# A recommendation tower with three pairwise-interaction layers: which products GpSimd makes, and who stores the gathered rows

## The chip, the cores and the metric

The kernel runs on one core of a Trainium2 chip. The metric is the device time of one execution in microseconds (us); before the change the median of three runs is 334.32 us (334.31 to 336.39). The engines are called as in the profile: PE is TensorE, DVE is VectorE, ACT is ScalarE, POOL is GpSimd, SP is SyncE.

## The reference

512 samples look up one row of 16 numbers in each of 32 tables; that gives `x0` of shape (512, 32, 16). Three layers follow, each with

```
xk = relu(einsum('bmd,bhd,mhk->bkd', x0, xk, W))      # k = 64 outputs
out = sum(xk, axis=2)                                  # over the 16 numbers
```

where `h` is 32 in the first layer (there xk is x0 itself) and 64 in the second and third. The three sums (192 numbers for each sample) and 16 numbers of context go through two dense layers with bias and relu (512, then 256 wide) and a last one to a single number. Everything is in 32-bit floats.

## The kernel before, in words

The samples are cut into 17 **parts**: parts 0 and 1 hold 16 samples, parts 2 to 16 hold 32 (`SIZES`, `C`). The layers are numbered 0, 1, 2; a **stage** (layer, part) is one layer of one part. A column of a tile is one (sample, number) pair, so a full part is 512 columns wide and a half part 256.

A stage of layer 1 or 2 has 2048 rows of products x0[m] * xk[h], which stand in 16 tiles of 128 rows, in four **groups** g0 to g3 of four tiles. A group is one multiplication of 128x2048 elements (xk repeated four times, times four tiles of `wide`), and then 16 matmul instructions' worth of work on PE (four tiles, two column halves, two records for each in 32-bit floats). Layer 0 uses symmetry: it has one group of four tiles and one tile of squares that ACT makes.

Where xk comes from: PE accumulates a stage in a bank of `ps_y`. ACT reads it through relu and writes it to PSUM (`ps_x1` after layer 0, `ps_x2` after layer 1), which is what DVE multiplies; for GpSimd, which multiplies from SBUF, ACT writes a second copy (`x1_copy`, `x2_copy`) with four more instructions; and it writes `both` (layers 0 and 1) or `x3` (layer 2), from which DVE makes the sums over 16 numbers (L325, L335, L338).

Most products are DVE's (L359), into five slots of `z`. GpSimd makes 27 of them (L302), into the two slots of `z_own`: product number n of GpSimd waits until PE has used number n-2. `on_pool` says which: before the change g3 of layer 1, g3 of layer 2 except in the parts of `PLAIN` (3, 5, 7, 9, 11), and g2 of layer 2 in the parts of `LATE` (14, 15); never in parts 0 and 1.

The order of the work is fixed by `TURNS`. A **turn** n (one for each part) is: stage (1, n), stage (0, n+1), stage (2, n-1). DVE, PE and ACT all go by it. So what layer 0 of a part gives is needed by layer 1 of that part one stage later, and what layer 1 gives is needed a whole turn later. In the turns 8 to 12 and 14 to 16 small pieces of the dense layers stand between stages (`MLP_AFTER`, on PE L497 to L508, with their relus on ACT at L419).

How `wide` comes about: GpSimd gathers table rows with indirect DMAs (L286, 128 in all, one column of indices each), a fixed number of them in each turn, on top of 16 at the start. When a part's rows are in SBUF they are written to DRAM (`park`, L238, twice in a row), and read back in two forms: `base` (L248, once into each of four partitions) and four loads for `wide` (L260, 1 MB each for a full part), each row group shifted by one row. There are three slots of `wide`; the load of group g of part p waits until the products of layer 2 of part p-3 that read the same bytes are made. All of this is on SP's queue, in the order park(p+1), load_base(p+1), load_wide(p+1). `load_base` waits until the park has landed. ACT turns `base` into `ps_x0` and into squares (`copy_base`).

At the start PE runs `SPARE_FIRST` pairs of matmuls whose result nobody reads (L522), from the moment the first rows are parked.

Of the kernel before, what the change touches and what calls it, by code (L numbers as in the profile page):

```python
# [11 lines left out]
B, F, D, K = 512, 32, 16, 64  # L12
P = 128
# [6 lines left out]
PARTS = len(SIZES)  # L20
# [6 lines left out]
def width(part):  # L27

    return C * SIZES[part] * D
# [22 lines left out]

SPARE_FIRST, SPARE, SPARE_END = 12, {0: 5, 2: 4}, 3

# [21 lines left out]
def on_pool(layer, part, g):  # L76
    if part in NONE:
        return False
    if layer == 1:
        return g == 3  # L80
    if layer == 2:
        return (g == 3 and part not in PLAIN) or (g == 2 and part in LATE)
    return False

# [26 lines left out]
def copies(part):  # L111

    return sum(n not in NONE for n in range(part + 1))
# [28 lines left out]
def build(nc, ins, out):  # L142
    rows = nc.dram_tensor("x0_rows", (PARTS, 2 * F * PW), F32, kind="Internal").ap()

    with ExitStack() as ctx:
        def sb(name, shape, dt=F32):
            return ctx.enter_context(nc.sbuf_tensor(name, shape, dt))
# [4 lines left out]
        def sem(name):  # L152
            return ctx.enter_context(nc.semaphore(name))
# [9 lines left out]
        z_own = sb("z_own", [P, OWN_SLOTS, 4, PW])  # L163
        x1_copy = sb("x1_copy", [P, PW])
        x2_copy = [sb(f"x2_copy{s}", [P, PW]) for s in range(2)]
# [44 lines left out]
        x2_ready = sem("x2_ready")  # L210
        x1_copied = sem("x1_copied")
        x2_copied = sem("x2_copied")
# [19 lines left out]
        def _(sp):  # L232
            sp.dma_start(ids[:], ins["ids"]).then_inc(ids_in, 16)

            def park(part):
                sp.wait_ge(rows_in[part], 16 * SIZES[part])
                run = SIZES[part] * D
                sp.dma_start(bass.AP(rows.tensor, part * 2 * F * PW, [[run, P], [F * width(part), 2], [1, run]]),  # L238
                             x0[:, BEGIN[part] * D:BEGIN[part + 1] * D].unsqueeze(1).broadcast_to([P, 2, run])
                             ).then_inc(rows_parked[part], 16)  # L240

# [22 lines left out]

            park(0)
            load_base(0)
            for part in range(PARTS):
                load_wide(part)
                if part < LAST:
                    park(part + 1)  # L270
                    load_base(part + 1)

# [5 lines left out]
        def _(pool):  # L278
# [11 lines left out]
            def multiply(layer, part, g):  # L290
                n = POOL_PRODUCTS.index((layer, part, g))
                if n >= OWN_SLOTS:
                    pool.wait_ge(z_used, consumed(POOL_PRODUCTS[n - OWN_SLOTS]))
                pool.wait_ge(wide_in[part % WIDE_SLOTS][g], 16 * (part // WIDE_SLOTS + 1))
                if layer == 1:
                    pool.wait_ge(x1_copied, 4 * copies(part))
                    one = x1_copy
                else:
                    pool.wait_ge(x2_copied, 4 * copies(part))
                    one = x2_copy[part % 2]  # L300
                pw = width(part)
                nc.gpsimd.tensor_tensor(z_own[:, n % OWN_SLOTS, :, 0:pw],  # L302
                                        one[:, 0:pw].unsqueeze(1).broadcast_to([P, 4, pw]),
                                        by_tile(tiles(part, 4 * g, 4 * g + 4), part), ALU.mult).then_inc(z_pool, 1)
# [65 lines left out]
        def _(act):  # L370
# [4 lines left out]
            def load_small_layers():  # L375
# [7 lines left out]
                act.dma_start(pooled2[K:K + NCTX], ins["context"]).then_inc(top_in, 16)  # L383

            def copy_base(part):
                pw = width(part)
                act.wait_ge(base_in[part % 2], 16 * (part // 2 + 1))
                if part > 0:
                    act.wait_ge(z_vector, vector_done(0, part - 1))
                nc.scalar.activation(ps_x0[:, 0:pw], base[part % 2][:, 0:pw], ACT.Copy).then_inc(x0_ready, 1)  # L390
                if part > 0:
                    act.wait_ge(z_used, consumed((0, part - 1, 1)))
                nc.scalar.activation(z_square[:, 0:pw], base[part % 2][:, 0:pw], ACT.Square).then_inc(square_ready, 1)  # L393
# [27 lines left out]

            low, high = slice(0, K), slice(K, P)
            copy_base(0)
            for turn, its in enumerate(TURNS):
                for layer, part in its:
# [3 lines left out]
                    if layer == 0:  # L429
# [3 lines left out]
                        relu(ps_x1, high, bank, half, x1_ready)  # L433
                        if part > 0 and pool_done(1, part - 1) > 0:
                            act.wait_ge(z_pool, pool_done(1, part - 1))
                        if part not in NONE:
                            relu(x1_copy, low, bank, half, x1_copied)
                            relu(x1_copy, high, bank, half, x1_copied)
                        if part > 1:
                            act.wait_ge(reduced01, part - 1)  # L440
                        relu(both[part % 2], low, bank, half, both_ready)
                    elif layer == 1:
# [6 lines left out]
                        if part not in NONE:  # L449
                            relu(x2_copy[part % 2], low, bank, half, x2_copied)  # L450
                            relu(x2_copy[part % 2], high, bank, half, x2_copied)
                        relu(both[part % 2], high, bank, half, both_ready)
                    else:
                        j = next(j for j, parts in enumerate(SUMS3) if part in parts)
# [181 lines left out]
```

## Time and profile before

| | |
|---|---|
| median of the runs (lowest, highest) | 334.32 us (334.31, 336.39) |
| the profiled execution, its own time | 337.51 us |
| its span, first to last instruction | 335.3 us |
| PE busy | 301.6 us, 90% |
| DVE busy | 275.6 us, 82% |
| POOL busy | 245.3 us, 73% |
| ACT busy | 160.1 us, 48% |
| 126 products on DVE, mean of one | 2130 ns |
| 27 products on POOL, mean of one | 4565 ns |
| 60 copies x1_copy and 60 copies x2_copy on ACT, mean of one | 379 ns |
| DMA, mean over the span | 231 GB/s, 77.31 MB |

Busy shares are means over the whole span; which engine the others wait for differs between the ramp (up to some 100 us), the middle and the end. The profiled execution is 3.19 us above the median of the timed ones.

### The profile page before, as it was taken

The page shows a single profiled execution, that of the slowest core. Times are in us where ns is not written, and L with a number is a line of the kernel's source. Part 1 is how long each engine was busy: PE and PEld are TensorE (multiplying, and loading weights), DVE is VectorE, ACT ScalarE, POOL GpSimd, SP SyncE. Part 2 cuts the span into 40 slices and gives each one's busy share as a digit, 9 for nine tenths or more (in the row PEclk, how much of TensorE's full clock was granted, in tenths as well). Part 3 has the DMA queues.
Part 4 walks back from the last instruction along what each step waited for, and adds up shares of the span by engine and source line. Part 5 has one row for each costly group of instructions (what it writes and reads, how often), then busy time and mean ns, then how long its engine had stood idle before and what let it go on. Part 6 is the DMA issues. An engine that isn't in the chain of part 4 may idle for free.

```text
span 335.3 us, 6610 instructions
## 1 busy us (share of the span) xinstructions
PE 301.6 (90%) x2720; PEld 198.4 (59%) x2720; DVE 275.6 (82%) x155; ACT 160.1 (48%) x426; POOL 245.3 (73%) x160
## 2 busy tenths in 40 slices
PE   0597598789998999899999999999999989999997
PEld 0375374655665666566665666566656666656665
DVE  0045785989999999999999999999999988849630
ACT  1024351637364474637473738283837474281403
POOL 4777778489979897688788884888786817538930
PEclk9999989799999999999999999999999999999999
DMA  5467878687969978869696868677775967000000
GB/s 174 95 223 267 306 257 311 247 286 272 337 222 333 336 254 311 318 237 330 227 323 249 311 251 287 258 275 276 269 292 190 356 252 287 3 0 2 0 2 0
DMA packets 22800, 77.31 MB, mean 231 GB/s; under 512 B 4754, under 2 KB 11794, under 8 KB 14963
## 3 DMA queue, kind: packets, MB, share of 16 engines
q1 hardware_dynamic: 17010, 73.48, 58.5%
q0 software_dynamic: 4096, 1.06, 3.3%
q10 hardware_dynamic: 1664, 2.36, 2.2%
q8 instruction: 21, 0.34, 0.4%
q14 instruction: 9, 0.07, 0.1%
HBM read 74.78 MB, written 2.10 MB: 229 GB/s over the span
## 4 chain that ended last, share of the span: by engine, by line
PE 44%; DVE 24%; ACT 4%; issue 4%; DVEq 0%; ACTq 0%
PE ps_y L567 40%; DVE z L359 23%; ACT ps_x L397 1%; PE ps_mlp L504 1%; DVE pooled L325 1%; PE ps_mlp L497 1%; ACT x_copy L397 1%; ACT x L397 1%; PE ps_y L586 1%; DVE sum L335 1%; PE ps_mlp L499 1%; ACT both L397 0%; PE ps_mlp L508 0%; PE ps_y L522 0%; ACT ps_x L390 0%
## 5 line engine op out<-in xcount | busy, mean ns | idle before, releaser
L359 DVE TENSOR_TENSOR z<-ps_x,wide 128x2048 f32<-128x2048 f32 (+1 forms) x126 | 261.5, 2130 | 41.8 <-DMA wide<-x_rows 22.6
L567 PE MATMUL ps_y<-z,w 128*64 128x256 f32 (+1 forms) x2016 | 221.4, 370 | 17.1 <-DVE z L359 15.5
L567 PEld LDWEIGHTS ps_y<-z,w 128*64 128x64 f32 x2016 | 139.3, 138 | 92.4 <-DVE z L359 21.8
L302 POOL TENSOR_TENSOR z_own<-x_copy,wide 128x2048 f32<-128x2048 f32 x27 | 123.1, 4565 | 35.9 <-ACT x_copy L397 24.2
L286 POOL DMA_INDIRECT x<-in_tables_dram,idx x128 | 121.6, 950 | 36.4 <-issue 35.3
L397 ACT ACTIVATE ps_x<-ps_y 64x256 f32<-64x256 f32 (+1 forms) x136 | 46.8, 344 | 99.9 <-PE ps_y L567 97.1
L567 PE MATMUL ps_y<-z_own,w 128*64 128x256 f32 x432 | 51.1, 379 | 0.0
L397 ACT ACTIVATE x_copy<-ps_y 64x256 f32<-64x256 f32 x120 | 45.5, 379 | 2.9
L567 PEld LDWEIGHTS ps_y<-z_own,w 128*64 128x64 f32 x432 | 30.9, 137 | 15.9 <-POOL z_own L302 0.4
L397 ACT ACTIVATE x<-ps_y 64x256 f32<-64x256 f32 (+1 forms) x34 | 12.4, 366 | 27.8 <-PE ps_y L567 27.3
L397 ACT ACTIVATE both<-ps_y 64x256 f32<-64x256 f32 (+1 forms) x68 | 24.9, 366 | 1.7
L522 PE MATMUL ps_mlp<-w 128*64 128x256 f32 x84 | 12.2, 454 | 12.5 <-DMA x_rows<-x 12.5
L390 ACT ACTIVATE ps_x<-base 128x512 f32<-128x512 f32 (+1 forms) x17 | 9.8, 577 | 22.8 <-DMA base<-x_rows 22.5
L522 PEld LDWEIGHTS ps_mlp<-w 128*64 128x64 f32 x84 | 7.6, 166 | 15.9 <-issue 14.4
L325 DVE TENSOR_REDUCE pooled<-both 128x32 f32<-128x512 f32 (+1 forms) x17 | 11.0, 645 | 0.1
L567 PE MATMUL ps_y<-z_square,w 128*64 128x256 f32 (+1 forms) x68 | 10.4, 381 | 0.0
L393 ACT ACTIVATE z_square<-base 128x512 f32<-128x512 f32 (+1 forms) x17 | 10.1, 595 | 0.2
L338 DVE TENSOR_REDUCE pooled<-x 64x32 f32<-64x512 f32 (+1 forms) x5 | 2.8, 567 | 7.3 <-ACT x L397 7.3
L404 ACT ACTIVATE pooled<-sum 64x32 f32<-64x32 f32 x12 | 2.7, 229 | 12.5 <-PE ps_y L567 12.4
L567 PEld LDWEIGHTS ps_y<-z_square,w 128*64 128x64 f32 x68 | 5.3, 144 | 2.3 <-issue 0.2
L504 PE MATMUL ps_mlp<-hid,top 128*128 128x160 f32 (+1 forms) x32 | 5.8, 326 | 0.0
L504 PEld LDWEIGHTS ps_mlp<-hid,top 128*128 128x128 f32 x32 | 4.8, 189 | 1.5 <-issue 1.5
(34 smaller groups left out, 42.3 us busy)
## 6 DMA issues: line engine op xcount, KB each, us to landing
wide<-x_rows SPq DMA_DIRECT2D x60, 1024.0 KB, 8.0
wide<-x_rows SPq DMA_DIRECT2D x8, 512.0 KB, 5.7
base<-x_rows SPq DMA_DIRECT2D x15, 256.0 KB, 3.0
x<-in_tables_dram,idx POOLq DMA_INDIRECT x128, 3.8
x_rows<-x SPq DMA_DIRECT2D x15, 128.0 KB, 10.0
w<-in_w_dram ACTq DMA_DIRECT2D x1, 1024.0 KB, 7.1
top<-in_W_top_dram ACTq DMA_DIRECT2D x1, 512.0 KB
base<-x_rows SPq DMA_DIRECT2D x2, 128.0 KB, 2.3
```

Of the source, the lines that this page charges most:

```text
L286: nc.gpsimd.indirect_dma_start(x0[:, n * D:(n + 1) * D], None, ins["tables"], bass.IndirectOffsetOnAxis(ap=idx[:, n:n + 1], axis=0)).then_ ...
L302: nc.gpsimd.tensor_tensor(z_own[:, n % OWN_SLOTS, :, 0:pw], one[:, 0:pw].unsqueeze(1).broadcast_to([P, 4, pw]), by_tile(tiles(part, 4 * g, ...
L325: nc.vector.tensor_reduce(pooled01[:, samples(part, part + 1)], both[part % 2][:, 0:width(part)].rearrange("p (s d) -> p s d", d=D), AX_X, ...
L335: nc.vector.tensor_reduce(sum3[:], x3[:].rearrange("p (s d) -> p s d", d=D), AX_X, ALU.add).then_inc(reduced2, 1)
L359: nc.vector.tensor_tensor(z[:, n % ZSLOTS, :, 0:pw], one.unsqueeze(1).broadcast_to([P, 4, pw]), by_tile(tiles(part, a, b), part), ALU.mult ...
L390: nc.scalar.activation(ps_x0[:, 0:pw], base[part % 2][:, 0:pw], ACT.Copy).then_inc(x0_ready, 1)
L393: nc.scalar.activation(z_square[:, 0:pw], base[part % 2][:, 0:pw], ACT.Square).then_inc(square_ready, 1)
L397: nc.scalar.activation(dst[rows, c * half:(c + 1) * half], ps_y[c * K:c * K + K, bank, 0:half], ACT.Relu).then_inc(done, 1)
L497: nc.tensor.matmul(ps_mlp[:, k * SLICE:k * SLICE + count], top1a[:, q], pooled01[:, cols], start=True, stop=False)
L504: mm = nc.tensor.matmul(ps_mlp[:, 0:count], top2[:, t, q], hid1[:, t, 0:count], start=t == 0, stop=t == N1 // P - 1)
L522: nc.tensor.matmul(bank[K * c:K * c + K, 0:256], w0[:, 0], w0[:].rearrange("p t k -> p (t k)")[:, 0:256], start=True, stop=True)
L567: mm = nc.tensor.matmul(ps_y[K * c:K * c + K, bank, 0:half], weights, moving[:, c * half:(c + 1) * half], start=t == 0, stop=t == total - 1)
```

## The change

GpSimd's 27 products are now all of layer 2: g3 in parts 2 to 16, g2 as well except in the five parts of `PLAIN`, and g1 as well in parts 14 and 15. Layer 1 is made by DVE alone, and `x1_copy` with its 60 copies is gone. The number of products on DVE stays 126. `park` moves from SP's queue to ACT's, two parts ahead: park(0) and park(1) stand at the start, park(p+2) after ACT's relus of stage (1, p). SP keeps `load_base` and `load_wide`. `SPARE_FIRST` goes from 12 to 9.

```diff
-SPARE_FIRST, SPARE, SPARE_END = 12, {0: 5, 2: 4}, 3
+SPARE_FIRST, SPARE, SPARE_END = 9, {0: 5, 2: 4}, 3
@@ on_pool
-    if layer == 1:
-        return g == 3
-    if layer == 2:
-        return (g == 3 and part not in PLAIN) or (g == 2 and part in LATE)
-    return False
+    return layer == 2 and (g == 3 or (g == 2 and part not in PLAIN) or (g == 1 and part in LATE))
@@ block.sync
-            park(0)
-            load_base(0)
             for part in range(PARTS):
+                load_base(part)
                 load_wide(part)
-                if part < LAST:
-                    park(part + 1)
-                    load_base(part + 1)
@@ block.scalar
+            def park(part):
+                act.wait_ge(rows_in[part], 16 * SIZES[part])
+                run = SIZES[part] * D
+                act.dma_start(bass.AP(rows.tensor, part * 2 * F * PW, [[run, P], [F * width(part), 2], [1, run]]),
+                             x0[:, BEGIN[part] * D:BEGIN[part + 1] * D].unsqueeze(1).broadcast_to([P, 2, run])
+                             ).then_inc(rows_parked[part], 16)
...
+            park(0)
             copy_base(0)
+            park(1)
...
                         relu(ps_x1, high, bank, half, x1_ready)
-                        if part > 0 and pool_done(1, part - 1) > 0:
-                            act.wait_ge(z_pool, pool_done(1, part - 1))
-                        if part not in NONE:
-                            relu(x1_copy, low, bank, half, x1_copied)
-                            relu(x1_copy, high, bank, half, x1_copied)
...
                         relu(both[part % 2], high, bank, half, both_ready)
+                        if part + 2 < PARTS:
+                            park(part + 2)
```

Three places in the order of the instructions. First DVE in the middle of the program, the turns 5 and 6, before: `ps_x1` is an operand of layer 1, `ps_x0` of layer 0, `ps_x2` of layer 2.

```order
L359 TENSOR_TENSOR z<-ps_x1,wide2 128x2048
L325 TENSOR_REDUCE pooled01<-both0 128x32
L359 TENSOR_TENSOR z<-ps_x1,wide2 128x2048 x2
L359 TENSOR_TENSOR z<-ps_x0,wide0 128x2048
L335 TENSOR_REDUCE sum3<-x3 128x32
L359 TENSOR_TENSOR z<-ps_x2,wide1 128x2048 x3
L359 TENSOR_TENSOR z<-ps_x1,wide0 128x2048
L325 TENSOR_REDUCE pooled01<-both1 128x32
L359 TENSOR_TENSOR z<-ps_x1,wide0 128x2048 x2
L359 TENSOR_TENSOR z<-ps_x0,wide1 128x2048
L359 TENSOR_TENSOR z<-ps_x2,wide2 128x2048 x4
```

The same place in the changed kernel.

```order
L338 TENSOR_TENSOR z<-ps_x0,wide0 128x2048
L314 TENSOR_REDUCE sum3<-x3 128x32
L338 TENSOR_TENSOR z<-ps_x2,wide1 128x2048 x2
L338 TENSOR_TENSOR z<-ps_x1,wide0 128x2048
L304 TENSOR_REDUCE pooled01<-both1 128x32
L338 TENSOR_TENSOR z<-ps_x1,wide0 128x2048 x3
L338 TENSOR_TENSOR z<-ps_x0,wide1 128x2048
L338 TENSOR_TENSOR z<-ps_x2,wide2 128x2048 x3
```

Layer 1 has one product more in every turn (one and three around the reduction instead of one and two), and layer 2 one less: two or three behind the product of layer 0 instead of three or four.

Second, the last ten products of POOL, before (parts 14, 15 and 16 use `wide2`, `wide0`, `wide1`; the layer is told by the copy).

```order
L302 TENSOR_TENSOR z_own<-x1_copy,wide2 128x2048
L302 TENSOR_TENSOR z_own<-x2_copy1,wide1 128x2048
L302 TENSOR_TENSOR z_own<-x1_copy,wide0 128x2048
L302 TENSOR_TENSOR z_own<-x2_copy0,wide2 128x2048 x2
L302 TENSOR_TENSOR z_own<-x1_copy,wide1 128x2048
L302 TENSOR_TENSOR z_own<-x2_copy1,wide0 128x2048 x2
L302 TENSOR_TENSOR z_own<-x2_copy0,wide1 128x2048
```

The last ten of the changed kernel.

```order
L281 TENSOR_TENSOR z_own<-x2_copy1,wide1 128x2048 x2
L281 TENSOR_TENSOR z_own<-x2_copy0,wide2 128x2048 x3
L281 TENSOR_TENSOR z_own<-x2_copy1,wide0 128x2048 x3
L281 TENSOR_TENSOR z_own<-x2_copy0,wide1 128x2048 x2
```

Parts 14 and 15 now have three products in a row for one stage, with two slots to put them in; before they had two, with one of layer 1 between.

Third, ACT near the start, the changed kernel, from its relus of stage (1, 0) to those of stage (0, 2) (`x0_rows<-x0` is park).

```order
L383 ACTIVATE ps_x2<-ps_y 64x128 x4
L383 ACTIVATE both0<-ps_y 64x128 x2
L367 DMA x0_rows<-x0 128x2x128
L383 ACTIVATE ps_x1<-ps_y 64x128 x4
L383 ACTIVATE both1<-ps_y 64x128 x2
L376 ACTIVATE ps_x0<-base0 128x512
L379 ACTIVATE z_square<-base0 128x512
L383 ACTIVATE ps_x2<-ps_y 64x128 x4
L383 ACTIVATE both1<-ps_y 64x128 x2
L367 DMA x0_rows<-x0 128x2x128
L383 ACTIVATE ps_x1<-ps_y 64x256 x4
```

Before there was no DMA among these. Park now stands between the relus of layer 1 and those of layer 0, and its wait for the gathered rows is a wait of ACT.

## Rows read from the trace of the kernel before

**Rows 1.** Timeline of DVE: start, duration (us), engine, line, operation, [idle before, its releaser].

```profile
28.16 1.23 DVE L359 TENSOR_TENSOR z<-ps_x,wide 128x1024 f32<-128x1024 f32 x1 [0.89 <-DMA wide<-x_rows]
31.96 1.23 DVE L359 TENSOR_TENSOR z<-ps_x,wide 128x1024 f32<-128x1024 f32 x1 [2.58 <-ACT ps_x L397]
39.42 6.82 DVE L359 TENSOR_TENSOR z<-ps_x,wide 128x2048 f32<-128x2048 f32 x5 [2.51 <-DMA wide<-x_rows]
47.39 2.29 DVE L359 TENSOR_TENSOR z<-ps_x,wide 128x2048 f32<-128x2048 f32 x1 [1.16 <-PE ps_y L567]
58.45 2.29 DVE L359 TENSOR_TENSOR z<-ps_x,wide 128x2048 f32<-128x2048 f32 x1 [4.04 <-DMA wide<-x_rows]
65.94 2.29 DVE L359 TENSOR_TENSOR z<-ps_x,wide 128x2048 f32<-128x2048 f32 x1 [0.36 <-PE ps_y L567]
74.47 2.29 DVE L359 TENSOR_TENSOR z<-ps_x,wide 128x2048 f32<-128x2048 f32 x1 [1.26 <-DMA wide<-x_rows]
104.54 0.67 DVE L325 TENSOR_REDUCE pooled<-both 128x32 f32<-128x512 f32 x1
```

**Rows 2.** Timeline of the start: spare matmuls, first product.

```profile
12.45 7.97 PE L522 MATMUL ps_mlp<-w 128*64 128x256 f32 x48 [12.45 <-DMA x_rows<-x]
17.86 1.23 DVE L359 TENSOR_TENSOR z<-ps_x,wide 128x1024 f32<-128x1024 f32 x1 [13.41 <-DMA wide<-x_rows]
```

**Rows 3.** Timeline of SP's queue: start and time of the DMA issue; parks and base loads.

```profile
28.55 0.37 SPq L238 DMA_DIRECT2D x_rows<-x  x1
33.57 0.51 SPq L248 DMA_DIRECT2D base<-x_rows  x1
36.74 0.63 SPq L238 DMA_DIRECT2D x_rows<-x  x1
49.88 0.51 SPq L248 DMA_DIRECT2D base<-x_rows  x1
```

**Rows 4.** The page, DMA issues: count, KB each, median us from issue to landing.

```profile
x_rows<-x SPq DMA_DIRECT2D x15, 128.0 KB, 10.0
x_rows<-x SPq DMA_DIRECT2D x2, 64.0 KB, 1.6
```

**Rows 5.** Timeline of the middle (turns 7 to 14), DVE.

```profile
139.30 0.68 DVE L325 TENSOR_REDUCE pooled<-both 128x32 f32<-128x512 f32 x1
155.89 0.68 DVE L325 TENSOR_REDUCE pooled<-both 128x32 f32<-128x512 f32 x1
156.48 17.67 DVE L359 TENSOR_TENSOR z<-ps_x,wide 128x2048 f32<-128x2048 f32 x8
189.14 2.29 DVE L359 TENSOR_TENSOR z<-ps_x,wide 128x2048 f32<-128x2048 f32 x1 [0.62 <-issue]
261.30 0.68 DVE L325 TENSOR_REDUCE pooled<-both 128x32 f32<-128x512 f32 x1
```

**Rows 6.** Timeline of turn 7, PE and ACT.

```profile
146.20 1.90 PE L567 MATMUL ps_y<-z_own,w 128*64 128x256 f32 x16
148.14 1.50 ACT L397 ACTIVATE ps_x<-ps_y 64x256 f32<-64x256 f32 x4 [6.85 <-PE ps_y L567]
152.09 1.50 ACT L397 ACTIVATE ps_x<-ps_y 64x256 f32<-64x256 f32 x4
```

**Rows 7.** Timeline of ACT in turn 5: a DMA issue beside activations that stand ahead of it.

```profile
104.59 0.33 ACTq L377 DMA_DIRECT2D top1a<-in_W_top_dram  x1
105.28 0.60 ACT L390 ACTIVATE ps_x<-base 128x512 f32<-128x512 f32 x1
```

**Rows 8.** The chain that ended last, two pieces: start, duration, what.

```profile
297.32 21.06 PE ps_y L567 x192
...
324.57 0.81 PE ps_x L551 x6
```

**Rows 9.** Timeline of the end, POOL and PE.

```profile
302.75 13.61 POOL L302 TENSOR_TENSOR z_own<-x_copy,wide 128x2048 f32<-128x2048 f32 x3 [6.08 <-PE ps_y L567]
322.15 1.95 PE L567 MATMUL ps_y<-z,w 128*64 128x256 f32 x16 [0.34 <-DVE z L359]
```

More of the change, by code:

```diff
@@ L163, in build @@
         z_own = sb("z_own", [P, OWN_SLOTS, 4, PW])
-        x1_copy = sb("x1_copy", [P, PW])
         x2_copy = [sb(f"x2_copy{s}", [P, PW]) for s in range(2)]
@@ L210, in build @@
         x2_ready = sem("x2_ready")
-        x1_copied = sem("x1_copied")
         x2_copied = sem("x2_copied")
@@ L233, in _ @@
             sp.dma_start(ids[:], ins["ids"]).then_inc(ids_in, 16)
[L235 to L240, printed above, removed]
             def load_base(part):
@@ L294, in multiply @@
                 pool.wait_ge(wide_in[part % WIDE_SLOTS][g], 16 * (part // WIDE_SLOTS + 1))
[L295 to L300, printed above, removed]
+                pool.wait_ge(x2_copied, 4 * copies(part))
+                one = x2_copy[part % 2]
                 pw = width(part)
```

## The prediction

> **What bounds the kernel now.** I read the page's busy shares first: three engines stand close together, so none is the bound everywhere and it must be read by stretch. Then DVE's timeline. Up to about 77 us DVE stops again and again, mostly for `wide` or for an x that hangs on it: 0.89, 2.58, 2.51, 1.16, 4.04, 0.36, 1.26 us [rows 1], 12.8 us together: the **ramp**. In the **middle** (turns 5 to 14, reductions at 104.54 and 261.30 us [rows 1, 5]) it hardly stops: a turn with a part of PLAIN in its layer-2 stage ("long") is eight products in 17.67 us [rows 5] and a reduction, 18.2 us; a "short" one has seven products and two reductions, 16.6 us (139.30 to 155.89 [rows 5]). The reader should see DVE as the bound there, with PE close by. At the **end** the chain of waits is one piece of PE, 21.06 us for 192 instructions without a gap, over (2,14), (1,16), (2,15) [rows 8]: PE is the bound there, 1.75 us for a group (16 instructions).
>
> Other constants: a product on DVE 2.20 us (17.67/8), a reduction's slot 0.6 (156.48 - 155.89 [rows 5]), a product on POOL 4.54 (13.61/3 [rows 9]). From PE's start on the last group to ACT's relus 1.94, from the x2 relus to the x1 relus behind them 3.95 (four relus, four copies, two for `both`, all of layer 1's output), the x1 relus 1.5 [rows 6].
>
> **Ramp.** The spares ran to 20.42, while the first product was there at 19.09, so the real matmuls wait for the spares [rows 2]. With 36 instructions instead of 48, even at the mean pitch of 0.166 us, they end by 18.4; the last ones ran faster, the first slower, so say 18.9: PE starts near 19.15 instead of 20.2 (as the last spares drain), **1.05 us** earlier. The next wait is for `wide` of part 1.
>
> Parks: alone one landed in 1.6 us, in general in 10.0 [rows 4]; that of part 3 was issued at 36.74 and the base load behind it at 49.88 [rows 3], so it lay 13.1 us in SP's queue behind 4 MB of `wide`. I take 3 us on ACT's own queue beside running loads; bounds 1.6 and 13.1; it is nearest to the lone one, since nothing large is ahead of it. Step by step: x1 of part 0 makes layer 1 of it end on DVE at 26.2; `wide` of part 1 is there by about 26.8 instead of 28.16; (1,1) starts 3.8 us after that as before (28.16 to 31.96 [rows 1]), 30.6. Part 2's rows are in only at about 28.5 [rows 3]; ACT reaches that park at 29.1, it lands at 32, and (0,2) starts 5.9 us later as before (base load behind the landed park at 33.57 [rows 3], product at 39.42 [rows 1]): **38.0**, 1.4 earlier. (1,2) follows 7.97 us later (39.42 to 47.39 [rows 1]): 45.9. It now has four products on DVE: until 55.0, where `wide` of part 3, queued right behind that of part 2 by 46 us, has landed (part 2's 4 MB and the park behind them took from 33.57 to 49.88 [rows 3], so from 32 they end near 48, and a quarter of that more is 52). So the waits of 4.04 and 1.26 go, and the extra product of 2.2 us stands in their place.
>
> What is late next is x1. Count from **t**, the end of the last DVE product of layer 1. Before, PE still had POOL's group: relus of x2 at t+0.1+1.75+1.94 = t+3.8, of x1 at t+7.7, x1 ready t+9.2. DVE filled that with 2.2+0.6+6.6 = 9.4 in a short turn: no stop. Now PE has one group: x2 relus at t+0.1+1.94 = t+2.0, x1 ready at t+2.0+3.95+1.5 = **t+7.5**; DVE fills 2.2+0.6+4.4 = **7.2** in a short turn, 8.8 in a long one. The removed x1_copy (four activations of 379 ns in the table) stands behind the x1 relus and gains nothing here, as the ACT work behind them is not waited for. The park's issue (0.63 us on SP [rows 3]) stands between the x2 and the x1 relus: bounds 0 and 0.63; I take 0, because ACT's queue issued a DMA at 104.59 while activations written ahead of it ran from 105.28 [rows 7], so it runs ahead of the engine.
>
> Thus (1,3) starts at 62.5 (before 65.94 [rows 1]); turn 3 is a short one: 7.5+0.6+6.6+2.2, so 17.0; (1,4) at 79.6, and (1,5) 18.2 later at 97.8, its reduction at 100.0 against 104.54: the ramp gives **4.5 us**. Bounds: 2 (parks twice as slow) and 12 (every wait gone).
>
> **Middle.** A short turn costs 7.5+0.6+6.6+2.2 = 16.9, 0.3 more than now. Where dense work stands behind (1, n), ACT has its relus ahead of x1 too: in turn 9 DVE stopped 0.62 us [rows 5] though 9.4 us were filled, so x1 was ready at about t+10.0, 0.8 later than without. Now that is 8.3 against 7.2 filled: 17.7 for the turn instead of 16.6+0.6 = 17.2. Long turns stay 18.2. Over turns 5, 7, 9, 11, 13: 0.3+0.3+0.5+0.5+0.3 = **1.9 us back**. The reduction of turn 14 comes at 258.9 against 261.30 [rows 5], 2.5 earlier. Were the park's issue not hidden, 5 x 0.6 = 3 more.
>
> **End.** PE trails DVE by 0.75 us more than before (its last group of layer 1 now comes from DVE and finds PE busy; a bound is 0 and one group, 1.75), so it begins (2,14) 2.5-0.75 = 1.75 us earlier than 297.32 [rows 8]. Then a **new wait**: POOL's product for g3 of part 14 needs the slot that g1 of the same stage holds. PE ends g1, POOL multiplies for 4.54 us plus about 0.1 each way, PE meanwhile has one group of 1.75: PE stands still for **2.95 us**. Queued behind it are (1,16), (2,15) and all that follows, so it goes to the end in full. Part 15 has the same: 2.95. Then POOL makes both products of part 16 behind that: its g3 is ready 4.65+4.54+4.54 = 13.7 us after g1 of (2,15) is used; PE gets there after 4.75+1.75 (g3 of part 15) + 3 x 1.75 + 1.1 (eight instructions of the dense layer at 0.81 for six [rows 8]) = 12.85: **0.9**. A wait of 0.34 for DVE's third product of part 16 [rows 9] goes. DVE's own extra product is hidden, as PE does not wait for it anywhere in that piece of the chain [rows 8]. Sum: 2.95+2.95+0.9-0.34 = **6.5**, and the tail behind is unchanged.
>
> **Sum**: -4.5 + 1.9 + 0.75 (PE trailing) + 6.5 = **+4.65**, on a profiled time of 337.51, which is 3.2 above the median of 334.32; I add it to the median: **339.0 us**. Costed at nothing: ACT's 60 copies, hidden by its idle time; POOL's products, 27 as before, two in a row taking 9.1 us of a turn of 17, made while PE has (1, n) and (0, n+1) to do; gathers, which are finished most of a turn before their park. If that cover went, (d) below is the price.
>
> **Rivals.**
> (a) *The queue does not matter.* A park on ACT's queue takes as long as on SP's, 13.1 us [rows 3]. Then `wide` of part 3 comes at about 60.8, the extra product is not covered, (1,5) starts 1.2 late instead of 4.5 early: 339.0+5.7 = 344.7. Against it: the wait was for 4 MB ahead in the same queue, and the lone one took 1.6 [rows 4]. The Trainium skill, "Trainium Kernel Development and Optimization", section Key Constraints, says that DMAs issued from several engines run on the same 16 DMA engines and interleave, and that spreading them only saves issue time; by that alone the park would gain nothing. But its page "DMA: Bandwidth & Descriptors", section Queues, rings and completion order, has each engine go round between rings, by which a short park is served beside `wide`. Chance 0.07.
> (b) *Faster: the ramp loses all its stops.* If the loads come so early that PE never idles long enough to slow down and all 12.8 us of [rows 1] go with the 1.05 of the spares, less 2.2 for the product moved forward, the ramp gives 11.7, not 4.5: 331.8; with the middle's 1.9 hidden as well, 329.9. It decides from 12.5 us of gain in the front. Against it: part 2's rows are gathered only at 28.5 [rows 3], and the 2.58 us hang on PE and ACT. Chance 0.11.
> (c) *Balanced.* The ramp gives 7 to 9, because PE keeps its pace through (0,2): now it is 5.8 us from the end of that product (39.42+2.2) to the next one of layer 1 at 47.39 [rows 1], where 20 instructions at the usual pace (2.2) and the relus (1.5) need about 4; that and a stop or two less give 334 to 337. Against it: PE stands idle before (0,2) almost as long as now. Chance 0.17.
> (d) *ACT stands at a park* because gathers are late, or the issue costs its 0.6 us each turn: 3 us and more, 342. For it: a wait of ACT now holds every relu behind it. Chance 0.10.
> (e) *Forecast*, 336 to 341, 0.55.
>
> **Numbers.** Range 332.5 to 343.5: it leaves out part of (b), (a) and the edge of (d). About 1% is what a measurement of this kernel can tell from no change (331.0 to 337.7). Slower by more: 0.37 of (e), (a), (d): 0.54. Faster by more: the better part of (b), 0.08. Within: 0.38.
>
> **What the profile would show.** Ramp: park rows of ACT's queue landing in about 3 us; no wait for `wide` from (0,3) on; the reduction of (1,4)'s sums (in turn 5) near 100.0. Middle: DVE stops of 0.3 us for x1 in turns 5, 7, 13, of about 1 in turns 9 and 11. End: PE waits for z_own three times, 2.95, 2.95 and 0.9 us. It would be wrong if POOL's third product of parts 14 and 15 did not make PE wait, if the middle's turns were other than 16.9 and 18.2 us, or if parks still landed in 10.

## The result: 3.6% slower, and the profile after

The changed kernel takes 347.52 us (median of 4 runs, 345.20 to 350.15) against 335.13 (4 runs, 334.31 to 336.39) of the kernel before: a ratio of 1.0355, interval 1.0298 to 1.0413. That is slower, as forecast, but by 12.4 us and not by 4.65, and outside the range of 332.5 to 343.5. (The forecast was added to 334.32, the median of the first three runs of the kernel before; a fourth run gives 335.13.)

The profiled execution took 345.20 us, its span is 343.0. First DVE's timeline of the changed kernel in the ramp (start, duration in us, engine, line, operation, [idle before, its releaser]); it answers to [rows 1]:

```profile
17.57 1.23 DVE L338 TENSOR_TENSOR z<-ps_x,wide 128x1024 f32<-128x1024 f32 x1 [13.34 <-DMA wide<-x_rows]
31.11 1.23 DVE L338 TENSOR_TENSOR z<-ps_x,wide 128x1024 f32<-128x1024 f32 x1 [2.58 <-ACT ps_x L383]
40.48 6.82 DVE L338 TENSOR_TENSOR z<-ps_x,wide 128x2048 f32<-128x2048 f32 x5 [4.43 <-DMA wide<-x_rows]
48.43 2.29 DVE L338 TENSOR_TENSOR z<-ps_x,wide 128x2048 f32<-128x2048 f32 x1 [1.14 <-PE ps_y L552]
50.97 8.88 DVE L338 TENSOR_TENSOR z<-ps_x,wide 128x2048 f32<-128x2048 f32 x4
65.21 2.29 DVE L338 TENSOR_TENSOR z<-ps_x,wide 128x2048 f32<-128x2048 f32 x1 [0.53 <-PE ps_y L552]
82.26 2.29 DVE L338 TENSOR_TENSOR z<-ps_x,wide 128x2048 f32<-128x2048 f32 x1 [0.66 <-issue]
102.64 0.68 DVE L304 TENSOR_REDUCE pooled<-both 128x32 f32<-128x512 f32 x1
```

The four products from 50.97 run without a stop: there is no wait for `wide` of part 3, as forecast. But (0,2) starts at 40.48, not at 38.0, and the reduction of turn 5 stands at 102.64, not at 100.0. The same view in the middle, against [rows 5]:

```profile
137.87 0.68 DVE L304 TENSOR_REDUCE pooled<-both 128x32 f32<-128x512 f32 x1
152.71 2.29 DVE L338 TENSOR_TENSOR z<-ps_x,wide 128x2048 f32<-128x2048 f32 x1 [0.39 <-issue]
154.91 0.68 DVE L304 TENSOR_REDUCE pooled<-both 128x32 f32<-128x512 f32 x1
188.71 2.29 DVE L338 TENSOR_TENSOR z<-ps_x,wide 128x2048 f32<-128x2048 f32 x1 [1.09 <-PE ps_y L552]
224.35 2.29 DVE L338 TENSOR_TENSOR z<-ps_x,wide 128x2048 f32<-128x2048 f32 x1 [0.81 <-PE ps_y L552]
261.79 0.68 DVE L304 TENSOR_REDUCE pooled<-both 128x32 f32<-128x512 f32 x1
```

The short turn 7, from reduction to reduction, takes 17.04 us against 16.9 forecast. The short turns have stops of 0.38 to 0.39 us (turns 5, 7, 13) and 1.09 and 0.81 (turns 9 and 11). The end on PE, against [rows 8, 9], where there was one piece of 192 instructions:

```profile
300.48 3.62 PE L552 MATMUL ps_y<-z_own,w 128*64 128x256 f32 x32
307.06 1.95 PE L552 MATMUL ps_y<-z_own,w 128*64 128x256 f32 x16 [2.95 <-POOL z_own L281]
308.83 8.80 PE L552 MATMUL ps_y<-z,w 128*64 128x256 f32 x80
324.03 1.95 PE L552 MATMUL ps_y<-z_own,w 128*64 128x256 f32 x16 [2.94 <-POOL z_own L281]
333.00 1.95 PE L552 MATMUL ps_y<-z_own,w 128*64 128x256 f32 x16 [0.56 <-POOL z_own L281]
```

Three new waits for POOL's products, 6.45 us together. The list of PE's waits sums them up (us in total, times, longest):

```profile
PE ps_y L552 <- POOL z_own L281: 6.5, 3, 3.0
```

And park, from the page's DMA issues (KB each, median us to landing), against [rows 4]:

```profile
x_rows<-x ACTq DMA_DIRECT2D x15, 128.0 KB, 1.9
```

In the median parks land five times sooner than before. The next sections ask why that bought nothing, and where the 8.5 us between the forecast and the result are.

### The profile page after: what moved, and what is told of

It reads as the page before. It is cut to its first block, busy times and chain, and to the rows that moved or that the text cites. A ratio compares the mean times of both kernels' runs of the same rounds, so it can differ in the third digit from the quotient of the medians.

```text
span 343.0 us, 6526 instructions
## 1 busy us (share of the span) xinstructions
PE 299.5 (87%) x2708; PEld 196.5 (57%) x2708; DVE 275.6 (80%) x155; ACT 137.2 (40%) x366; POOL 244.8 (71%) x160
## 4 chain that ended last, share of the span: by engine, by line
PE 39%; DVE 15%; issue 13%; POOL 6%; ACT 3%; POOLq 1%; DVEq 0%; ACTq 0%
PE ps_y L552 36%; DVE z L338 14%; POOL z_own L281 6%; ACT ps_x L383 1%; POOLq L141 1%; PE ps_mlp L489 1%; ACT x_copy L383 1%; PE ps_y L571 1%; ACT ps_x L376 1%; DVE sum L314 1%; PE ps_mlp L482 0%; PE ps_y L507 0%; ACT x L383 0%; DVE pooled L304 0%; PE ps_mlp L484 0%
## 5 line engine op out<-in xcount | busy, mean ns | idle before, releaser
L552 PE MATMUL ps_y<-z_own,w 128*64 128x256 f32 x432 | 49.8, 380 | 6.5 <-POOL z_own L281 6.5
L383 ACT ACTIVATE x<-ps_y 64x256 f32<-64x256 f32 (+1 forms) x34 | 12.4, 365 | 45.0 <-PE ps_y L552 44.5
L383 ACT ACTIVATE x_copy<-ps_y 64x256 f32<-64x256 f32 x60 | 22.7, 378 | 1.5
L507 PE MATMUL ps_mlp<-w 128*64 128x256 f32 x72 | 9.9, 432 | 12.1 <-DMA x_rows<-x 12.1
L507 PEld LDWEIGHTS ps_mlp<-w 128*64 128x64 f32 x72 | 6.1, 159 | 14.8 <-issue 13.2
(34 smaller groups left out, 42.3 us busy)
```

What stands on the lines that cost most here:

```text
L383: nc.scalar.activation(dst[rows, c * half:(c + 1) * half], ps_y[c * K:c * K + K, bank, 0:half], ACT.Relu).then_inc(done, 1)
L507: nc.tensor.matmul(bank[K * c:K * c + K, 0:256], w0[:, 0], w0[:].rearrange("p t k -> p (t k)")[:, 0:256], start=True, stop=True)
L552: mm = nc.tensor.matmul(ps_y[K * c:K * c + K, bank, 0:half], weights, moving[:, c * half:(c + 1) * half], start=t == 0, stop=t == total - 1)
```

## The experiments

Times are medians of timed runs, each set beside the kernel before on the same chip (335.3 to 335.4 us there). The **reduction of turn 5** and that of **turn 14**, marks of the prediction, cut each profile into ramp, middle and end.

**The two kernels once more.** The changed kernel, unedited:

> The changed kernel once more, unchanged, for a second profiled execution and more timed ones. The one profile of it is 7.7 us of span over before (343.0 against 335.3), which is the 6.5 us forecast for the end, 1.9 less 1.6 in the middle, and a ramp that gave 1.9 us instead of 4.5; but the timed medians are 12.4 us apart. Theory A (what the profile shows is typical, the further 4.7 us are scatter): the ratio comes out at 1.02 to 1.025. Theory B (in most executions something else is late that the one profile does not show): the ratio stays near 1.035, and this profile, if it is of a slower execution, has waits for wide or for base in the middle that the first has not.

347.02 us (345.04 to 347.24, 6 runs), 1.0327 (1.0297 to 1.0357). The kernel before, unedited:

> The kernel before once more, unchanged, for a second profiled execution. The one on which the sums were made took 337.51 us, while 17 further executions had a median of 335.31 us. Theory A: that excess of 2.2 us lies in the ramp, where loads of wide arrive by chance earlier or later, and in a typical execution the reduction in turn 5 comes at 102 to 103 us instead of 104.54, from there on everything as before (156.8 us to the reduction of turn 14). Rival: the ramp is the same and the excess is in the middle or at the end.

335.61 us (12 runs), 1.0014 (0.9995 to 1.0033). Its profiled execution has a span of 333.1 us, close to its median, where the one that I had read has 335.3. DVE's timeline of it:

```profile
41.32 6.81 DVE L359 TENSOR_TENSOR z<-ps_x,wide 128x2048 f32<-128x2048 f32 x5 [3.48 <-DMA wide<-x_rows]
49.10 2.29 DVE L359 TENSOR_TENSOR z<-ps_x,wide 128x2048 f32<-128x2048 f32 x1 [0.97 <-PE ps_y L567]
56.34 2.29 DVE L359 TENSOR_TENSOR z<-ps_x,wide 128x2048 f32<-128x2048 f32 x1 [0.22 <-DMA wide<-x_rows]
65.42 2.29 DVE L359 TENSOR_TENSOR z<-ps_x,wide 128x2048 f32<-128x2048 f32 x1 [1.96 <-PE ps_y L567]
102.39 0.67 DVE L325 TENSOR_REDUCE pooled<-both 128x32 f32<-128x512 f32 x1
259.12 0.67 DVE L325 TENSOR_REDUCE pooled<-both 128x32 f32<-128x512 f32 x1
```

The wait of 4.04 us for `wide` of part 3 [rows 1] is 0.22 here, the one of 1.26 us is not there at all, and turn 5's reduction stands at 102.39 instead of 104.54. So those waits are not in every execution. In their place (1,3) waits 1.96 us for its x1 (0.36 in [rows 1]). Against this profile and that of `e1_again` (span 344.8; reductions at 102.78 and 261.94) the whole difference of 11.7 us divides so:

| stretch | before | changed | difference | forecast |
|---|---|---|---|---|
| start to turn 5's reduction | 102.39 | 102.78 | +0.4 | -4.5 (against 104.54) |
| turn 5's to turn 14's | 156.73 | 159.16 | +2.4 | +1.9 |
| turn 14's to the end | 73.98 | 82.86 | +8.9 | +7.25 |

The first row compares one profile with one, and is less certain than the others: turn 5's reduction lies between 101.74 and 104.14 in the six profiles of the changed kernel and of edits that keep its order up to there (`e4_no_late`, `e6_keep_clock`, `e7_hold_wide`, `e9_own3` below), while the middle differs by less than 0.1 us among them.

**The parts of the change alone.** First park on ACT's queue, two parts ahead, and nothing else; the edit to the kernel before:

```diff
-            park(0)
-            load_base(0)
             for part in range(PARTS):
+                load_base(part)
                 load_wide(part)
-                if part < LAST:
-                    park(part + 1)
-                    load_base(part + 1)
@@ block.scalar, as in the change: park(0), park(1) at the start, and behind the relus of (1, part)
+                        if part + 2 < PARTS:
+                            park(part + 2)
```

> The kernel before with only park moved to ScalarE's queue, two parts ahead; GpSimd's products, x1_copy and the 12 spare pairs as before. Theory A: the wait for wide before (0,3) (4.04 us in the kernel before) shrinks to about 1.5 and the one before (0,4) goes; (0,2) comes 1 us later, as a park that meets the loads of the part before still takes 6 us; 2 to 3 us faster than before, ratio 0.992. Theory B (a park that waits in ScalarE's order is issued late in the middle too and the loads of wide lose their slack): slower by 3 to 5 us, ratio 1.01, with DVE waiting for wide in the middle.

336.24 us (12 runs), 1.0020 (0.9998 to 1.0041). The expectation missed: the move gives nothing. In its profile DVE still stands ahead of (0,2):

```profile
42.25 6.82 DVE L348 TENSOR_TENSOR z<-ps_x,wide 128x2048 f32<-128x2048 f32 x5 [4.60 <-DMA wide<-x_rows]
```

Second, the new division of the products alone (with `x1_copy` gone), park back on SP's queue and 12 spares; the edit to the changed kernel is the last one turned round:

```diff
-SPARE_FIRST, SPARE, SPARE_END = 9, {0: 5, 2: 4}, 3
+SPARE_FIRST, SPARE, SPARE_END = 12, {0: 5, 2: 4}, 3
@@ block.sync: park(0), load_base(0); in the loop load_wide(part), park(part + 1), load_base(part + 1)
@@ block.scalar: no park
```

> The kernel before with only GpSimd's products moved (all 27 in layer 2, no x1_copy); park stays on SP's queue, 12 spare pairs. Theory A: the extra product in turn 2 is hidden by the wait for wide before (0,3), the middle costs 1.9 us more, the end 6.4 to 7: 7 to 8 us slower, ratio 1.022, and PE waits for z_own 2.95, 2.95 and about 0.6 us. Theory B gives the same 7 to 8 here, so that with e2 the two parts add up to the whole; if the products cost 12 us alone, the further time is theirs.

346.71 us (344.73 to 348.48, 6 runs), 1.0331 (1.0295 to 1.0366): all of the loss, and more than expected. The division of the products carries it; park and spares together change nothing that these runs can tell.

**The end.** Without the third product of a stage on POOL, which goes back to DVE:

```diff
-NONE, PLAIN, LATE = (0, 1), (3, 5, 7, 9, 11), (14, 15)
+NONE, PLAIN, LATE = (0, 1), (3, 5, 7, 9, 11), ()
```

> The changed kernel with LATE empty: GpSimd makes two products of layer 2 in parts 14 and 15, not three, so none of them needs a slot that its own stage still holds; DVE makes one more in each. Both theories: PE's three waits for z_own (2.95, 2.94, 0.56 us) go, DVE's two more products lie in its idle time there (7.2 and 2.2 us); 6 us faster than the changed kernel, ratio to before about 1.004 (A) or 1.017 (B). Rival: DVE's extra products delay the products of (1,16) and (2,15), and 2 us of the 6 come back.

340.20 us (6 runs), 1.0152 (1.0125 to 1.0179), 6.8 below the changed kernel. Both waits of 2.95 us are gone, and the last is 0.98 instead of 0.56. So 6.8 us come back for 5.9 - 0.4 = 5.5 us of waits: something beside the waits hangs on them. In the profiles the stretch from turn 14's reduction to the end is 75.4 us here, 81.2 in the profile of after and 82.9 in that of `e1_again`. The same waits can be taken away with the products left on POOL, by a third slot for them (and one less for DVE, so that the memory holds):

```diff
-WIDE_SLOTS, ZSLOTS, OWN_SLOTS, Y_BANKS = 3, 5, 2, 3
+WIDE_SLOTS, ZSLOTS, OWN_SLOTS, Y_BANKS = 3, 4, 3, 3
```

> The changed kernel with three slots of z_own instead of two (and four of z instead of five, to make room). Theory A (the waits at the end are for the slot that the same stage still holds): the waits of 2.95 and 2.94 us go, since the third product of parts 14 and 15 finds a free slot, though LATE is kept; end part 6 us shorter, and about 341 us if VectorE's four slots do not hold it back in the middle. Rival (GpSimd cannot make three products in the time that one stage leaves): the waits stay at 2 us or more.

338.82 us (6 runs), 1.0112 (1.0062 to 1.0163): 8.2 less than the changed kernel. PE now passes through all three groups of POOL's products (the timeline's rows with x48):

```profile
302.02 5.35 PE L552 MATMUL ps_y<-z_own,w 128*64 128x256 f32 x48
307.20 8.80 PE L552 MATMUL ps_y<-z,w 128*64 128x256 f32 x80
315.83 5.35 PE L552 MATMUL ps_y<-z_own,w 128*64 128x256 f32 x48
```

It was the slots, then: with the same 27 products on POOL and one slot more for them the waits are gone, the 0.56 too. The middle is as in the changed kernel (159.18 us), so four slots are enough for DVE there. Again the gain is larger than the 6.45 us of waits. A part of the rest is that a stand costs somewhat more than its length: the three groups of a stage, start to start, take 8.35 us in the profile of after (300.48 to 308.83) and 5.18 here (302.02 to 307.20), so 3.17 us for a stand of 2.95. A further part stands in the profile of `e1_again`, PE's timeline and two windows of 8 us (busy time of PE, its weight loads, DVE, ACT and POOL with counts, then PE's granted clock, the DMA share and GB/s):

```profile
307.20 3.42 PE L552 MATMUL ps_y<-z_own,w 128*64 128x256 f32 x16 [2.95 <-POOL z_own L281]
310.40 9.07 PE L552 MATMUL ps_y<-z,w 128*64 128x256 f32 x80
```

```profile
296.00:304.00 8.00, 7.35 (x66) 4.32 (x62) 4.33 (x3) 4.44 (x13) 1.38 (x1) 1.00 0.00 0
304.00:312.00 8.00, 5.05 (x34) 2.91 (x32) 3.10 (x3) 1.10 (x4) 8.00 (x3) 0.79 0.00 0
```

The same window in the profile of after:

```profile
304.00:312.00 8.00, 5.05 (x48) 3.36 (x48) 4.56 (x4) 1.10 (x4) 8.00 (x3) 1.00 0.01 2
```

Behind the stand of 2.95 us **the granted clock falls**: 0.79 on the window's mean, so for a part of it the lower of the clock's two levels (1.2 and 2.4 GHz), where after has the upper one throughout. And the group takes 3.42 us instead of 1.95; the next begins at 310.40 instead of 308.83. Less the 0.14 us by which this profile is behind, that is 1.4 us more in the group, and the five groups behind it take 0.3 more (to 319.30, against 317.46). The table's end of 82.86 against 81.21 is this. And `e1_again` was one of four of its six executions that took 347.0 to 347.24, while two took 345.04 and 345.24. To keep PE at work through the wait, I put spare matmuls ahead of the group that waits (they write `ps_mlp`, so PE first makes sure that ACT has read it):

```diff
+                    if product in ((2, 14, 3), (2, 15, 3)):
+                        pe.wait_ge(hid_ready, HIDS * (len(CHUNKS) - 1))
+                        spare(5, ps_mlp)
```

> The changed kernel with five more pairs of spare matmuls ahead of group g3 in stages (2,14) and (2,15), where TensorE otherwise stands still for 2.95 us. Theory A: in two thirds of the executions the wait lowers TensorE's clock (in the second profile of the changed kernel the group behind it took 3.42 us instead of 1.95), which costs 1.5 to 1.9 us; with the spares, 2.34 us at full speed, the wait is short, every execution is like the faster ones: median 345.1 us, 1.9 us below the changed kernel's 347.0. Rival (the two levels of the changed kernel have another cause, in the ramp): the median stays at 347, or the spares push g3 back and it gets slower.

346.12 us (345.46 to 347.39, 6 runs), 1.0318 (1.0287 to 1.0348). In its profile there is no fall:

```profile
304.62 2.33 PE L507 MATMUL ps_mlp<-w 128*64 128x256 f32 x20
307.77 1.95 PE L555 MATMUL ps_y<-z_own,w 128*64 128x256 f32 x16 [0.82 <-POOL z_own L281]
```

and from turn 14's reduction to the end it is 81.2 us. But the profile of after has no fall either, without spares. In the time it is undecided: the median is 0.9 lower, the means are 346.24 and 346.44. The ramp's scatter (turn 5's reduction at 103.34 in this profile) is as large as the effect. That the fall makes the slower ones of the timed runs is not shown.

**Park beside loads.** The profile gives for park's line of the changed kernel the landing as least, median and most:

```profile
DMA to landing us min/median/max: 1.7/1.9/10.7
```

The long ones are the first of 128 KB: issued at 27.41 and 37.91, with the base loads behind them at 33.26 and 48.67, so 5.8 and 10.7 us. Each was issued behind loads of `wide` on SP's queue: 2 MB issued from 22.89 to 25.94, of which some had landed, and 4 MB from 33.81 to 37.08 (SP's timeline):

```profile
33.81 3.27 SPq L247 DMA_DIRECT2D wide<-x_rows  x4
48.67 0.51 SPq L235 DMA_DIRECT2D base<-x_rows  x1
```

The next, issued at 61.63, was in before 64.39; the last load of `wide` ahead of it had been issued 9 us earlier, at 52.2. The second long one is there again in `e1_again` and `e2_park_only`, where the base load follows 10.4 and 10.2 us behind the park. To see whether the other queue's bytes are the cause, I held back half of `wide` of part 2 until park(3) was in:

```diff
                 for g in range(4):
+                    if part == 2 and g == 2:
+                        sp.wait_ge(rows_parked[3], 16)
```

> The changed kernel with the loads of g2 and g3 of wide of part 2 issued only when the park of part 3 has landed. In the changed kernel that park, issued at 37.9 us on ScalarE's queue with 4 MB of wide under way on the other, landed after 10.8 us, while parks issued with nothing under way land in 1.9. Theory A (a park shares the DMA engines with the loads and takes as long as they last): it now lands 3 to 5 us after its issue, at 41 to 43. Rival B (it is slow on ScalarE's queue in itself or its issue is late): still about 10. The time of the kernel stays within 2 us of the changed kernel's, as the loads held back are needed only after 50 us.

```profile
DMA to landing us min/median/max: 1.7/1.9/4.7
34.75 10.59 SPq L249 DMA_DIRECT2D wide<-x_rows  x4
```

With half the bytes ahead of it the landing of this park falls from 10.7 to 4.7 us (issued at 39.47; SP goes on with the held loads at about 44.2). So the load under way makes it long, though it stands in another queue. The park ahead of it, whose loads were left as they were, has no landing in this list; its base load follows 6.3 us behind it (27.89 to 34.19), as in the changed kernel. The kernel as a whole gains nothing, 347.38 us (4 runs), 1.0345 (1.0302 to 1.0387), since the held loads come later.

**The start's clock.** In the kernel before, PE stands still for 3.80 us ahead of (0,2) and the granted clock is 0.62 on the mean of the window from 42 to 46 us. Nine spare pairs at first as in the change, and eight more before part 2, on the kernel before:

```diff
-SPARE_FIRST, SPARE, SPARE_END = 12, {0: 5, 2: 4}, 3
+SPARE_FIRST, SPARE, SPARE_END = 9, {0: 5, 2: 4, 3: 8}, 3
```

> The kernel before with 9 instead of 12 spare pairs at the start and 8 spare pairs more behind stage (1,1), where TensorE stands still for 3.8 us and then runs the group of (0,2) in 3.5 us instead of 1.95. Theory A: the clock stays up, (0,2) to (1,2) takes 6.5 instead of 8.0 us, and of these 1.5 us about 1 reaches the end, unless the load of wide of part 3 swallows it: ratio to before 0.997. Rival: the wait for wide before (0,3) grows by as much, ratio 1.000. The three spare pairs fewer at the start give nothing at the end in either, as the next wait is for wide of part 1.

334.38 us (12 runs), 0.9966 (0.9941 to 0.9990), as Theory A had it. The granted clock of the same window is 1.00, and the stop ahead of (1,2) is gone. DVE waits 3.55 us for `wide` of part 3; as the two profiles of the unedited kernel have 4.04 and 0.22 there, this one can't tell how much of the gain such a wait takes back:

```profile
40.41 9.01 DVE L359 TENSOR_TENSOR z<-ps_x,wide 128x2048 f32<-128x2048 f32 x6 [2.99 <-DMA wide<-x_rows]
57.69 2.29 DVE L359 TENSOR_TENSOR z<-ps_x,wide 128x2048 f32<-128x2048 f32 x1 [3.55 <-DMA wide<-x_rows]
```

**The middle's stops.** If x1 comes late because four copies of x2 for POOL stand ahead of its relus on ACT, they can be made behind them:

```diff
                         relu(both[part % 2], low, bank, half, both_ready)
+                        if part > 0:
+                            copy2(part - 1, (n - 1) % Y_BANKS)
                     elif layer == 1:
...
-                        if part > 1 and pool_done(2, part - 2) > 0:
-                            act.wait_ge(z_pool, pool_done(2, part - 2))
-                        if part not in NONE:
-                            relu(x2_copy[part % 2], low, bank, half, x2_copied)
-                            relu(x2_copy[part % 2], high, bank, half, x2_copied)
@@ block.tensor, before the stage that takes the bank again
+                        if its not in NONE:
+                            pe.wait_ge(x2_copied, 4 * copies(its))
```

> The changed kernel with the four activations of x2_copy moved behind ScalarE's x1 relus of the next stage. Theory A (in short turns VectorE waits for x1, which stands behind x2_copy): x1 is ready 1.6 us earlier, the stops of 0.39 us in turns 5, 7, 13 and of 1.09 and 0.81 in turns 9 and 11 go, reduction of turn 5 to that of turn 14 in 157 us instead of 159.2, median 344.7 instead of 347.0. Rival (the stops come from TensorE, which is behind): they stay, 347.

341.83 us (340.03 to 343.76, 6 runs), 1.0214 (1.0163 to 1.0265), 5.2 below the changed kernel; expected were 2.3. Turn 5 to turn 14 takes 156.03 us instead of 159.16; the stops of the short turns are gone, but for 0.27 us in turn 9. ACT's timeline shows the new order, x1 right behind x2:

```profile
128.77 0.78 ACT L383 ACTIVATE both<-ps_y 64x256 f32<-64x256 f32 x2
129.57 1.50 ACT L383 ACTIVATE ps_x<-ps_y 64x256 f32<-64x256 f32 x4
131.09 0.78 ACT L383 ACTIVATE both<-ps_y 64x256 f32<-64x256 f32 x2
131.90 1.59 ACT L383 ACTIVATE x_copy<-ps_y 64x256 f32<-64x256 f32 x4
```

Beyond that it also takes away the stops of 0.53 and 0.66 us in the turns 3 and 4, and the wait of 0.65 us for `hid` near 298. The rest of its ramp (turn 5's reduction at 100.39) I can't tell from the scatter of one profile.

**All together**, once on the changed kernel (no third product on POOL, copies late, spares as above) and once on the kernel before (copies late, spares as above; its products stay as they were):

> The changed kernel with all three of its costs taken away: LATE empty (6.8 us in e4), x2_copy behind the x1 relus (2.3 forecast), 8 spare pairs behind stage (1,1) (1.0 in e8): 337 us, still 1.5 above the kernel before, because the turns that have one more product on VectorE early are no longer covered by a wait.

> The kernel before with x2_copy behind the x1 relus, 9 spare pairs at the start and 8 behind stage (1,1): the stops of 0.62 and 0.34 us in turns 9 and 11 go and the two or three us in which ScalarE is ahead of x1 in turns 14 and 15 help TensorE little: 1 us less than e8, about 333.4, ratio 0.994, faster than both kernels.

On the changed kernel 333.13 us (12 runs), 0.9950 (0.9919 to 0.9980), where 337 was expected: the single steps add up as they were measured, 347.0 - 6.8 - 5.2 - 1.0 = 334.0, with 5.2 for the copies and not 2.3. On the kernel before **331.55 us** (329.89 to 333.60, 10 runs), 0.9896 (0.9859 to 0.9933). This beats both kernels, and the expectation of 333.4. Against `e8_before_warm` the late copies are worth 2.8 us here. The difference of the two combinations, 1.6 us, is what the new division (with two of POOL's products back on DVE) and park's move still cost once the two faults are mended; their profiles differ by 0.1 us in the ramp, 0.5 in the middle and 2.0 at the end, where `e11_combo_after` still has a wait of 0.98 us for POOL. DVE's timeline of the last one:

```profile
101.54 0.67 DVE L325 TENSOR_REDUCE pooled<-both 128x32 f32<-128x512 f32 x1
257.09 0.67 DVE L325 TENSOR_REDUCE pooled<-both 128x32 f32<-128x512 f32 x1
```

155.55 us between them, 1.2 less than before, and none of PE's groups at the end waits for POOL.

## Why the prediction was right and wrong

**The middle: right.** Forecast 1.9 us, measured 2.4; stops of 0.38 to 0.39 us for 0.3, and 1.09 and 0.81 for about 1.1. The chain behind it (relus of x2, copies, relus of x1) is the one that `e10_copy_late` shortened, and the stops went, but for 0.27 us. The size of that edit was mis-sized in its expectation (2.3 for 5.2).

**The end: right in its waits, wrong in their price.** 2.95, 2.94 and 0.56 us against 2.95, 2.95 and 0.9, each at the group named; from turn 14's reduction to the end it is 81.21 in the profile of after, 7.2 more than in `e5_before_again`, forecast 7.25. The term that failed is the *price* of a wait of PE: I charged its length alone. In three of the five profiles of kernels that kept the two waits unfilled (the changed kernel once more, `e7_hold_wide`, `e10_copy_late`) the clock fell behind the first one and the group took 3.3 to 3.4 us for 1.95; in the other two (after, `e3_products_only`) it did not, and behind the second wait it fell in none. That is the 1.6 us which lies between the table's 8.9 and the forecast. The two levels of the times of `e1_again` fit it, but only the profiled ones show the clock.

**The ramp: wrong, and that is the larger miss** (forecast -4.5 us, +0.4 in the table). It has two halves.

The first is the step "the waits of 4.04 and 1.26 go", counted as a gain over the kernel before. They were one execution's: `e5_before_again`, with nothing changed, has 0.22 us and nothing there, and its turn 5 comes 2.15 us earlier (102.39 for 104.54). The sum went on to add the gain to a median of which that profiled execution lay 3.2 us above. A gain that consists in removing an execution's excess cannot be taken from a median that doesn't have the excess. Against 102.39 the forecast of 100.0 would have been -2.4.

The second is the start of (0,2), forecast at 38.0 and found at 40.48. Everything behind it in the ramp held: from (0,2) to (1,2) 7.95 us (forecast 7.97), on to (1,3) 16.78 (16.6), on to (1,4) 17.05 (17.1), and a long turn of 18.17 (18.2). So the extra product was not paid in full either. In `e5_before_again` the same two steps take 16.32 and 16.59, so turns 2 and 3 cost 0.46 us each for the extra product, as the short turns of the middle do: it fills most of the 1.96 us that (1,3) waited for x1, which now comes earlier, as the prediction says of **t**. What was late was the data. "I take 3 us on ACT's own queue beside running loads" chose the lone row of [rows 4], because nothing large stood ahead of it *in its queue*. What counted was what was under way on the DMA engines. Part 2's park took 5.8 us, so it landed at about 33.2 for 32, though it was issued 1.7 us sooner than forecast; and from its base load to (0,2) it was 7.2 us for the 5.9 of [rows 3] and [rows 1], which again was one execution's (6.8 in `e5_before_again`, 6.6 in `e1_again`, 7.2 in `e2_park_only`). Part 3's park took 10.7 us, near the upper bound of 13.1, and cost nothing: `wide` of part 3 was there in time.

Over all 14 profiles the move of park does not bring (0,2) forward: it starts at 38.9 to 42.3 us in the nine with park on ACT's queue, at 39.4 to 42.4 in the five with park on SP's, and the mean of both is 40.6. That also explains the 104.95 of `e3_products_only`: its (0,2) came at 42.36 and its (1,2) at 50.71, and from there its steps are those of the changed kernel.

**The rivals.** Of (a) the premise came (parks in the ramp are little faster than before, 5.8 and 10.7 us for 5.0 and 13.1), but not what it was to do: there is no wait for `wide` of part 3. The sentence of the Trainium skill, "Trainium Kernel Development and Optimization", Key Constraints, that DMAs of several engines share the same 16 and interleave, agrees with these rows: 10.7 us behind 4 MB of the other queue, 4.7 behind half of it. Rival (b), that all stops of the ramp go, did not occur: 4.43, 1.14, 0.53 and 0.66 us are there from (0,2) on. Nor did (c), that PE keeps its pace through (0,2): (1,2) still waits 1.14 us for PE.

**Costed at nothing, and rightly:** park's issue on ACT. It ran at 149.12, while activations written ahead of it ran until 150.30, and x1's relus followed 3.93 us behind x2's (147.19 to 151.12), not 3.95 + 0.6; rival (d) had no case. The removal of `x1_copy` gained nothing that any run shows.

What stays open is why the loads of the ramp come by up to some 3 us earlier or later from one execution to the next, and whether the clock's fall at the end makes the two levels of the timed runs. The spares' own gain ((1,1) at 31.11 for 31.96) is no larger than that scatter.

## What to carry to other kernels

A wait may be counted, as cover for added work or as a gain when it goes, only if it is there in a second execution; and a difference read in one profile must be added to that profile's own time, or first be corrected by how far it lies from the median. When a producer makes more pieces of one stage in a row than it has slots, each further piece has to wait for a slot of the same stage, and the consumer stands for the producer's whole time less one group (here 4.54 + 0.2 - 1.75 = 2.99 us by the estimate, 2.95 measured, in two places); one more slot was worth 8.2 us. On an engine that evicts for two readers, write first what the reader at the bound waits for: moving four copies behind the next relus gained 5.2 us on the changed kernel and 2.8 on the kernel before.

## What I had not expected of the hardware

- A store of 128 KB from ACT's queue landed in 1.9 us in the median of 15, in 5.8 when 2 MB of loads had been issued from SP's queue up to 1.5 us ahead of it, in 10.7 with 4 MB up to 0.8 us ahead, and in 4.7 with half of the 4 MB held back.
- The same stand of TensorE of 2.95 us, at the same place, was followed by a fall of its clock (0.79 over a window of 8 us, a group 3.42 us long) in three profiles and by none in two others.
- ScalarE's queue issued a DMA in the midst of activations written ahead of it, at no cost to them (149.12 within 148.71 to 150.30).
